# A graph transformer layer: the combine and the routing stages joined into one batched stage that writes the output itself

**Profiler page.** The page is one execution under the profiler, slowest core; times in us unless marked ns, Lnnn a source line. Parts: engine busy times, 40 slices in busy tenths (PEclk is TensorE's granted clock), DMA queues, the critical chain, the costliest instruction groups (busy, mean ns, idle before and its releaser), DMA issues. The chain is left out here.

```text
span 2455.4 us, 46626 instructions
## 1 busy us (share of the span) xinstructions
PE 1987.3 (81%) x11608; PEld 1654.3 (67%) x11608; DVE 1716.7 (70%) x4626; ACT 1022.3 (42%) x2218; POOL 1422.9 (58%) x1318
## 2 busy tenths in 40 slices
PE   5999658998989898989897984001999999999993
PEld 4888546666666666666664773001999999999992
DVE  4888568788777888877875776112777777777772
ACT  2555223333333333333332332221666666566662
POOL 1333167777777777777773342771566556556652
PEclk9999868888788888887887555555999999999996
DMA  6222356667666667666764552224777777777776
GB/s 193 90 90 88 100 152 193 195 190 196 194 190 193 195 195 194 195 192 193 194 187 122 165 166 76 95 102 142 213 224 209 202 217 220 207 205 220 218 203 182
DMA packets 250851, 429.50 MB, mean 175 GB/s; under 512 B 48136, under 2 KB 170864, under 8 KB 250568
## 3 DMA queue, kind: packets, MB, share of 16 engines
q1 hardware_dynamic: 183960, 264.90, 33.8%
q0 software_dynamic: 66864, 164.30, 25.6%
HBM read 355.94 MB, written 79.84 MB: 177 GB/s over the span
## 5 line engine op out<-in xcount | busy, mean ns | idle before, releaser
L609 POOL DMA_INDIRECT edge_G<-node_table,edge_idx x784 | 749.2, 956 | 283.3 <-issue 243.8
L873 PE MATMUL edge_O<-edge_G,edge_oh 128*128 128x264 f32 x1568 | 480.2, 470 | 0.0
L873 PEld LDWEIGHTS edge_O<-edge_G,edge_oh 128*128 128x128 f32 x1568 | 359.1, 236 | 77.4 <-issue 0.5
L1572 POOL TENSOR_TENSOR ffn_w_low<-ffn_w_whole,ffn_w_high 128x1536 fp32r<-128x1536 f32 x55 | 193.4, 3517 | 294.5 <-ACT ffn_w_high L1754 294.5
L837 PE MATMUL edge_R<-edge_erw,edge_oht 128*128 128x32 f32 x1582 | 226.5, 300 | 88.8 <-ACT edge_oht L772 88.5
L837 PEld LDWEIGHTS edge_R<-edge_erw,edge_oht 128*128 128x128 f32 x1582 | 218.8, 220 | 110.5 <-issue 87.7
L799 ACT ACTIVATE edge_weights<-edge_q 128x56 f32<-128x56 f32 x112 | 24.8, 221 | 621.1 <-DVE edge_q L702 621.1
L1588 POOL DMA_INDIRECT running_output<-ffn_y,ffn_tags x108 | 231.8, 2146 | 24.9 <-issue 23.8
L1644 DVE TENSOR_TENSOR ffn_w_low<-ffn_w_whole,ffn_w_high 128x1408 fp32r<-128x1408 f32 x110 | 195.2, 1775 | 57.6 <-ACT ffn_w_high L1754 57.6
L1754 ACT ACTIVATE ffn_w_high<-ffn_w_whole 128x1408 fp32r<-128x1408 f32 x165 | 233.0, 1412 | 2.7 <-DMA ffn_w_whole<-in_w13T 1.9
L717 DVE TENSOR_TENSOR edge_G<-edge_G,edge_weights 128x1792 f32<-128x1792 f32 x112 | 225.6, 2014 | 0.2 <-ACT edge_weights L799 0.2
(11 more groups left out here) (322 smaller groups left out, 5834.6 us busy)
## 6 DMA issues: line engine op xcount, KB each, us to landing
ffn_w_whole<-in_w13T SPq DMA_DIRECT2D x112, 704.0 KB, 5.9
edge_dstb<-in_dst_cols SPq DMA_DIRECT2D x114, 448.0 KB
ffn_w_whole<-in_w2T SPq DMA_DIRECT2D x56, 768.0 KB, 6.3
aggregate<-edge_osum SPq DMA_DIRECT2D x112, 132.0 KB, 2.3
ffn_xr<-rows_by_expert SPq DMA_DIRECT2D x56, 258.0 KB, 2.7
edge_G<-node_table,edge_idx POOLq DMA_INDIRECT x784
node_table<-proj_proj POOLq DMA_DIRECT2D x50, 144.0 KB, 2.1
aggregate<-zeros SPq DMA_DIRECT2D x1, 6600.0 KB
```

The source lines that it names most:

```text
L609: pool.indirect_dma_start(G[:, b, t, :], None, table, bass.IndirectOffsetOnAxis(idx[:, b, t:t + 1], 0)).then_inc(gathered[b], 16)
L873: pe.matmul(pO[c][:, 0:AGG], oh[:, c, t, :], G[:, b, t, 0:AGG], start=(t == 0), stop=False)
L1572: pool.tensor_tensor(w_low[2][:, b, :, :], w_whole[2][:, b, :, :], w_high[2][:, b, :, :].bitcast(F32), ALU.subtract).then_inc(w_low_ok[2], 1)
```

**Timings so far.**

| stretch of the span | us, read to about 5 us | PE / DVE / POOL busy within it |
|---|---|---|
| project and mix, edges | 0 to 1340 | PE 92% (100 to 300) and 91% (420 to 1300) |
| combine | 1340 to 1507 | 97% / 78% / 39% at 1420 to 1440, clock 0.50 |
| route: choice and ranks | 1507 to 1542 | one after the other, on DVE |
| route: rows sent | 1542 to 1673 | 0% / 15% / 76% |
| table of blocks, regions cleared, first loads | 1673 to 1704 | under 60% on DVE, else idle |
| experts | 1704 to 2424 | 96% / 75% / 60% |
| copy to the output | 2427 to 2455 | 0%; DMA share 0.72 to 0.77 |

**Reference program.**

```python
xn = _layernorm(x)
x = x + gnn(xn, edge_attr_16, edge_attr_4, ..., src, dst) + mix(xn, w_qkv, w_out, b_out)   # gnn: sums of weighted messages / sums of weights
flat = _layernorm(x)
logits = flat @ router_w.T
probs = softmax(logits)
topk_probs, topk_idx = top_k(probs, 2)
topk_probs = topk_probs / (sum(topk_probs) + 1e-09)
gates = einsum('nk,nke->ne', topk_probs, one_hot(topk_idx, 8))
h = silu(einsum('nc,ehc->neh', flat, w1)) * einsum('nc,ehc->neh', flat, w3)
y = einsum('neh,ech->nec', h, w2)
x = x + einsum('ne,nec->nc', gates, y)
```

**Patch.**

- x plus bias is made on GpSimd in the first stage, for every tile, and stored to a tensor in device memory; `combine` no longer loads x.
- `combine` and `route` become one stage, `combine_and_route`, written out without a loop, over 10 batches of 5 tiles. Each transfer of it covers 5 tiles. VectorE writes the graph part to PSUM, and adds x plus bias to it from there.
- The routing goes batch by batch: 23 small VectorE operations (5 tiles x 8 experts each), placed at five points of each tile's work, two batches behind. The experts are chosen on the logits, the ranks within a batch come from six TensorE products, and a running base per expert carries the ranks from batch to batch. The rows of each batch are sent while later batches are computed.
- ScalarE normalises x2 straight into both copies of the row that is sent; the normalised rows are not kept for all nodes.
- x2 is stored to the output itself, and the experts add to the output; `finish` is gone. Rows of padding are left out by a bounds check.
- The table of blocks and the clearing of the ends of the regions move to the end of the new stage. In `experts`, the low part of the second weight is made in two halves, at other places of VectorE's order.

```diff
+    xb_d = nc.dram_tensor("biased_rows", [NP, DIM], F32).ap()
...
+            def biased_rows(i, b):
+
+                pool.wait_ge(x_in[b], 16 * i + 16)
+                pool.wait_ge(biased_stored[b], 16 * i)
+                pool.tensor_tensor(xb[:, b, :], xt[:, b, :], bias[:, :], ALU.add).then_inc(biased[b], 1)
+                pool.wait_ge(biased[b], i + 1)
+                hold(pool)
+                pool.dma_start(xb_d[ds((2 * i + b) * P, P), :], xb[:, b, :]).then_inc(biased_stored[b], 16)
+
+            pool.wait_ge(bias_in, 16)
+            biased_rows(0, 0)
+            biased_rows(0, 1)
+
+            @turns(pool, TURNS, last=True)
             def _(i):
                 for b in range(2):
                     t = 2 * i + b
+                    if exists(i, b, 2):
+                        biased_rows(*other(i, b, 2))
...
-            combine(nc, x, xnT_d, agg_d, mix, b_out, router, ident, eps_col, zeros, total_d, xn, logits)
-            route(nc, xn, logits, sent_d, counts)
-        experts(nc, sent_d, counts, w13T, w2T, ident, zeros, total_d)
-        finish(nc, total_d, out)
+        block_table = outer.enter_context(nc.sbuf_tensor("block_table", [1, 2, NBLK + 2], I32))
+        turns_i = outer.enter_context(nc.sbuf_tensor("filled_turns", [1, 2], I32))
+        combine_and_route(nc, xnT_d, agg_d, mix, router, ident, eps_col, zeros, xb_d, sent_d, block_table, turns_i, out)
+        experts(nc, sent_d, block_table, turns_i, w13T, w2T, ident, out)
...
+        pm, pT, pl, pr, rden_bank = [ps("m0"), ps("m1"), ps("m2")], [ps("T0"), ps("T1")], ps("l"), ps("rank"), ps("graph")
+        gr = rden_bank[:, 2 * T * GHEADS:2 * T * GHEADS + DIM]
+        logits = pl[:, 0:T * E].rearrange("p (t e) -> p t e", e=E)
+        ranks = pr[:, 0:(T + 1) * E].rearrange("p (t e) -> p t e", e=E)
...
+            def load(j):
+                p = j % LB
+                if j >= LB:
+                    sp.wait_ge(gr_ok, T * (j - LB + 1))
+                    hold(sp)
+                sp.dma_start(ag[:, p, :, :], tiles_of(agg_d, j)).then_inc(agg_in[p], 16)
+                if j >= LB:
+                    sp.wait_ge(mixed, T * (j - LB + 1))
+                    hold(sp)
+                    sp.wait_ge(xa_ok, T * (j - LB + 1))
+                    hold(sp)
+                sp.dma_start(xT[:, p, :, :], xnT_d[j * T:(j + 1) * T, :, :].rearrange("t p n -> p t n")).then_inc(rows_in[p], 16)
+                sp.dma_start(xb[:, p, :, :], tiles_of(xb_d, j)).then_inc(rows_in[p], 16)
...
+                    sp.dma_start(tiles_of(out, j), x2[:, j % 2, :, :]).then_inc(stored[j % 2], 16)
...
+            for j in range(NB):
+                r = j % RB
+                pool.wait_ge(route_step, after(j, SLOTS))
+                hold(pool)
+                for t in range(T):
                     for k in range(2):
-
-                        pool.indirect_dma_start(sent_d, bass.IndirectOffsetOnAxis(slot_now[:, b, k:k + 1], 0), rows[:, b, k, :], None,
-                                                bounds_check=E * CAP - 1, oob_is_err=False).then_inc(sent[b], 16)
-            for b in range(RB):
-                pool.wait_ge(sent[b], 32 * (NT // RB))
+                        pool.indirect_dma_start(sent_d, bass.IndirectOffsetOnAxis(slot_i[:, r, k, t:t + 1], 0), rows[:, r, t, k, :], None,
+                                                bounds_check=E * CAP - 1, oob_is_err=False).then_inc(sent[r], 16)
...
+            def graph_part(n):
+                j, t = divmod(n, T)
+                dve.wait_ge(rden_ok, j + 1)
+                inverse = rden_of(j)[:, t * GHEADS:(t + 1) * GHEADS].rearrange("p (h o) -> p h o", o=1).to_broadcast([P, GHEADS, GDIM])
+                dve.tensor_tensor(gr.rearrange("p (h d) -> p h d", h=GHEADS),
+                                  ag[:, j % LB, t, 0:DIM].rearrange("p (h d) -> p h d", h=GHEADS), inverse, ALU.mult).then_inc(gr_ok, 1)
+
+            def add_biased(n):
+                j, t = divmod(n, T)
+                dve.wait_ge(gr_ok, n + 1)
+                dve.wait_ge(rows_in[j % LB], 32 * (j // LB) + 32)
+                dve.tensor_tensor(xa[:, n % 2, :], gr, xb[:, j % LB, t, :], ALU.add).then_inc(xa_ok, 1)
+
+            def add_rows(n):
+                j, t = divmod(n, T)
+                dve.wait_ge(xa_ok, n + 1)
+                dve.wait_ge(mixed, n + 1)
+                if t == 0 and j >= 2:
+                    dve.wait_ge(stored[j % 2], 16 * (j // 2))
+                    dve.wait_ge(rows_ok, T * (j - 1))
+                dve.tensor_tensor(x2[:, j % 2, t, :], xa[:, n % 2, :], pm[n % 3][:, 0:DIM], ALU.add).then_inc(x2_ok, 1)
...
+                elif k == CHOSEN:
+                    ins = dve.tensor_tensor(taken[:, 0:T, :], chosen[:, 0, :, :], chosen[:, 1, :, :], ALU.add)
+                elif k == 12:
+                    dve.wait_ge(exp_ok, j + 1)
+                    ins = dve.tensor_reduce(tile_sum[:, :], ex[:, :, 0:E], AX.X, ALU.add)
...
+            def route_slot(n, i):
+
+                j, k = divmod(5 * (n - 2 * T - 1) + i, 5 * T)
+                if 0 <= j < NB and k < OPS:
+                    route(j, k)
...
+            for n in range(NT + 2 * T + 1):
+                j, t = divmod(n, T)
+                tile, normal = n < NT, t == 1 and 1 <= j <= NB
+                if tile:
+                    add_rows(n)
+                route_slot(n, 0)
+                if normal:
+                    inverse_deviations(j - 1)
+                if tile:
+                    moments(n)
+                route_slot(n, 1)
+                if normal:
+                    negated_means(j - 1)
+                if n + 1 < NT:
+                    graph_part(n + 1)
+                route_slot(n, 2)
+                if tile:
+                    gather_moments(n)
+                route_slot(n, 3)
+                if n + 1 < NT:
+                    add_biased(n + 1)
+                if t == 2 and j + 1 < NB:
+                    weight_sums(j + 1)
+                if t == 3 and j + 1 < NB:
+                    inverse_sums(j + 1)
+                route_slot(n, 4)
...
+            def normalise(n):
+                j, t = divmod(n, T)
+                if t == 0:
+                    act.wait_ge(shift_ok, j + 1)
+                    if j >= RB:
+                        act.wait_ge(sent[j % RB], 32 * T * (j // RB))
+                act.activation(rows[:, j % RB, t, :, 0:DIM], x2[:, j % 2, t:t + 1, :].to_broadcast([P, 2, DIM]), ACT.Identity,
+                               bias=shift_by[:, j % 2, t:t + 1], scale=rs[:, j % 2, t:t + 1]).then_inc(rows_ok, 1)
...
+            def rank(j):
+
+                pe.wait_ge(route_step, after(j, CHOSEN))
+                every = taken[:, :, :].rearrange("p t e -> p (t e)")
+                pe.matmul(pr[:, 0:(T + 1) * E], upper[:, :], every, start=True, stop=False, skip_group_check=True)
+                for s in range(1, T + 1):
+                    last = pe.matmul(pr[:, s * E:(T + 1) * E], ones[:, :], every[:, 0:(T + 1 - s) * E], start=False, stop=(s == T), skip_group_check=True)
+                last.then_inc(ranked, 1)
...
-                        pool.indirect_dma_start(total_d, bass.IndirectOffsetOnAxis(tags[:, b, tt, 0:1].bitcast(I32), 0),
-                                                y[:, b, tt, :], None, compute_op=ALU.add).then_inc(stored[b], 16)
+                        pool.indirect_dma_start(out, bass.IndirectOffsetOnAxis(tags[:, b, tt, 0:1].bitcast(I32), 0), y[:, b, tt, :], None,
+                                                bounds_check=NODES - 1, oob_is_err=False, compute_op=ALU.add).then_inc(stored[b], 16)
...
-            def low_weights(i, b, j):
+            def low_weights(i, b, j, k0=0, k1=KC):
 
                 dve.wait_ge(w_high_ok[j], 2 * i + b + 1)
-                dve.tensor_tensor(w_low[j][:, b, :, :], w_whole[j][:, b, :, :], w_high[j][:, b, :, :].bitcast(F32),
-                                  ALU.subtract).then_inc(w_low_ok[j], 1)
+                low = dve.tensor_tensor(w_low[j][:, b, k0:k1, :], w_whole[j][:, b, k0:k1, :], w_high[j][:, b, k0:k1, :].bitcast(F32), ALU.subtract)
+                if k1 == KC:
+                    low.then_inc(w_low_ok[j], 1)
...
+                        if g == 2:
+                            low_weights(*after, 1, 1, 2)
...
+                        if g == 0:
+                            low_weights(*after, 0)
+                        if g == 1:
+                            low_weights(*after, 1, 0, 1)
...
-def finish(nc, total_d, out):
-    with ExitStack() as ctx:
-        sb, ps, sem, sems, hold = tools(nc, ctx, "fin")
-        copied = sem("copied")
-        block = ctx.enter_context(nc.Block())
-
-        @block.sync
-        def _(sp):
-            rows = [a.rearrange("n d -> (n d)").rearrange("(p m) -> p m", p=P) for a in (out, total_d[0:NODES, :])]
-            sp.dma_start(rows[0], rows[1]).then_inc(copied, 16)
-            sp.wait_ge(copied, 16)
```

(150 more changed lines are left out.)

448 lines of the change are left out of this document (186 added, 262 removed).

**Outcome.** Run time went down by 7.8%.

The changed kernel takes 2263.86 us (median of 4 runs, 2260.96 to 2264.32) where the kernel before takes 2454.14 us beside it: a ratio of 0.922, with a 95% interval of 0.92 to 0.924. That is 190 us less; 172 us were forecast. The profiled execution took 2263.49 us, with a span of 2261.9 us and a mean granted clock of 0.888.

The account below looks back on a forecast made before the run. Combine was taken as bound by TensorE at the lower clock, the sending by GpSimd's queue. Savings of 130 + 19 + 26 us less 3 us gave 172 us off, 2281 us predicted, range 2256 to 2310.

Parts of the forecast that it names:

- The direction: Whole kernel: the change makes it faster, chance 0.98; same 0.01, slower 0.01.
- the three large savings: Savings forecast: 130 us in combine and route, 19 us in block table and clearing, 26 us from dropping the final copy.
- TensorE at the full clock and VectorE at 2.9 us a tile: New stage: alternative case with VectorE setting the tile time, giving 2260 us in all; no chance of its own given.
- the rows are sent while the tiles are computed: New stage: sending hides under the tiles except for the last batch, 15 us; part of 130 us saved in combine and route.
- The last copy: End of the kernel: copying the result to the output goes, 6.4 MB at 247 GB/s, 26 us saved.
- The table of blocks and the clearing of the regions: Between sending and experts: this work runs beside the last sending, saving some 19 of 31 us.
- a tile of combine is held by TensorE at the lower clock: Combine before: TensorE, 19.48 of 20 us busy at clock 0.50, limits a tile to about 3.1 us; new stage 3.3 us.
- VectorE needs 2.9 us a tile, just less than TensorE: New stage: VectorE loses normalisation and a wait, gains 4.6 small operations of about 0.18 us, near 2.9 us a tile.
- 16.5 us for a batch of tiles and 12.7 us for its sends: New stage: a batch's tiles take longer than its ten rows' transfers, so sending hides except for the last batch.
- 203 for the stage and 12 behind it: New stage 203 us: 5 first loads, 165 tiles, 18 last routing, 15 last sending; behind it, table and clearing work left over.
- 3 us for the sums on GpSimd in the first stage: First stage: making biased rows on GpSimd, 0.74 us a tile on an engine with room, costs 3 us.
- The expert stage: Expert stage: left as it is, within 5 us.

**Why the prediction was right, and where its steps missed.**

The forecast was 172 us less (2281 us, with a range of 2256 to 2310); measured were 190 us less, 2263.86 us, inside the range. The direction and the three large savings stood. The limit of a tile was wrong, and the sizes of four terms were off. That the time still fell within the range is in part luck: a tile was forecast 1.0 us too long, 50 us over all tiles, but the new stage, with what stands behind it up to the experts, came out only 27 us shorter than forecast, because the sends then set its length. A loss in the first stage that was put too small took some of that back. An alternative that the prediction named, TensorE at the full clock and VectorE at 2.9 us a tile, gave 2260 us, but its tile was too long as well.

**The main cause: the rows are sent while the tiles are computed.** Before, 100 indirect transfers of GpSimd, 1.29 us apart, ran for 127.7 us with TensorE idle, after all tiles and all routing. In the changed kernel the same 127.7 us begin when the first batch has its slots. With the changed kernel's sends held back until the last batch was routed, it took 2363.04 us (one run) in place of 2263.86: the overlap is worth 99 us of the 190. Neither side slows the other: apart, the sends took 127.1 us and the tiles 112.8, together 127.7 and 113.4. The prediction had right that the two overlap, and wrong which of them is the longer, as said below. Faster tiles, and routing laid between them, are the next largest part: with the sends held back it was still 145.1 us from the stage's first load to its first send, where it was 199.6 us before.

**The last copy.** It was forecast at 26 us, 6.4 MB at 247 GB/s. The kernel before, with x2 and the experts' rows put straight into the output and no last copy, took 27 us less (2426.66 against 2453.71 us), and in the changed kernel the stretch behind the experts' last transpose fell from 47.3 to 23.2 us. Right.

**The table of blocks and the clearing of the regions.** Forecast 19 us, since they would run beside the last sending. From the last row sent to the experts' first transpose it was 38.9 us before and 16.6 us after, 22.3 us less; the clearing now starts at 1494.4 us, 25 us ahead of the last send. Right, a little small.

**Wrong: a tile of combine is held by TensorE at the lower clock, and a tile of the new stage takes 3.3 us.** The new stage took 2.31 us a tile. The step failed where it took a busy share of 97% at a granted clock of 0.50 (1.2 GHz) for the limit. The trace before already had the answer in the next window:

```profile
1420.00:1440.00 20.00, 19.48 (x64) 15.99 (x63) 15.68 (x57) 6.61 (x26) 7.87 (x13) 0.50 0.53 159
1440.00:1460.00 20.00, 14.53 (x64) 11.91 (x63) 14.79 (x57) 7.16 (x27) 8.59 (x14) 0.76 0.55 170
```

At 0.50 and at 0.76 the same 64 TensorE records pass in 20 us (the first number of each engine is its busy time, the last three are clock, DMA share and GB/s). Only the busy time falls, to 14.53 us. An engine whose rate doesn't follow its own clock is not the limit, though at 0.50 it was close to one: 19.48 us for the 6.25 tiles of that window are 3.1 us a tile, an estimate. What was, shows in the timeline of before (start, duration, what, and in brackets the idle time before it):

```profile
1427.48 0.73 POOL L1225 TENSOR_TENSOR comb_xb<-comb_x,comb_bias 128x256 f32<-128x256 f32 x1
...
1428.33 0.43 DVE L1251 TENSOR_TENSOR comb_xa<-comb_gr,comb_xb 128x256 f32<-128x256 f32 x1 [0.57 <-POOL comb_xb L1225]
1428.67 0.41 DVE L1286 TENSOR_SCALAR comb_xn<-comb_x,comb_mv,comb_rs 128x256 f32<-128x256 f32 x1
...
1429.02 0.42 DVE L1266 TENSOR_TENSOR comb_x<-comb_xa,comb_m 128x256 f32<-128x256 f32 x1
...
1430.12 0.56 POOL L1227 DMA_DIRECT2D running_output<-comb_x  x1 [1.90 <-DVE comb_x L1266]
...
1430.69 0.74 POOL L1225 TENSOR_TENSOR comb_xb<-comb_x,comb_bias 128x256 f32<-128x256 f32 x1
```

It is a ring of 3.21 us: GpSimd's sum, VectorE's addition of it, the normalisation of the tile before (which stands next in VectorE's order), x2, and GpSimd's store of x2, behind which alone the next sum can start. GpSimd is busy 8 of 20 us and still sets the pace with VectorE. With GpSimd's sum moved from combine to the first stage and nothing else changed in combine, a tile took 2.81 us in place of 3.20, with the same TensorE work: 72 of its records passed in 20 us at a clock of 0.67, where before 64 passed at 0.76. The change breaks the ring by making the biased rows in the first stage and by storing through the other queue. The rest of it (batched loads, sums of weights for five tiles at once, the normalisation on ScalarE) takes another 0.5 us off each tile; no run takes these apart. The 2.31 us also needed a higher clock than the forecast assumed, by the estimate of 3.1 us above, and no run holds the clock down to show by how much.

**Wrong: VectorE needs 2.9 us a tile, just less than TensorE.** The sum added mean durations of small operations, about 0.18 us each. In the stage they cost less, as the timeline of the changed kernel shows for one tile:

```profile
1403.84 0.43 DVE L1362 BATCH_NORM_STATS2 mid_stats<-mid_x 128x6 f32<-128x256 f32 x1
1404.18 0.18 DVE L1388 TENSOR_TENSOR mid_shifted<-mid_l,mid_tile_max 128x40 f32<-128x40 f32 x1
1404.28 0.15 DVE L1375 SCALAR_TENSOR_TENSOR mid_shift_by<-mid_mv,mid_rs 128x5 f32<-128x5 f32 x1
1404.35 0.42 DVE L1341 TENSOR_TENSOR mid_graph<-mid_agg,mid_graph 128x256 f32<-128x256 f32 x1
1404.68 0.19 DVE L1390 SCALAR_TENSOR_TENSOR mid_key<-mid_shifted,mid_order 128x40 f32<-128x40 f32 x1
1404.80 0.18 DVE L1367 BATCH_NORM_AGGREGATE mid_mv<-mid_stats 128x2 f32<-128x6 f32 x1
```

An operation of 0.43 us is followed 0.34 us after its start, one of 0.18 us after 0.10 us: the records overlap by about 0.08 us where one doesn't wait for the other's result. Five routing operations per tile, laid between the tile's own, so cost 0.10 to 0.12 us each. The prediction also left out that VectorE's reciprocals and clamps are done once for five tiles now. How much of the difference each of the two makes was not measured.

**Missed: with tiles that fast, the sending becomes the limit.** The forecast had 16.5 us for a batch of tiles and 12.7 us for its sends, with the last batch's sends left over. Measured are 11.6 us a batch (5 x 2.31) and 12.9 us for its ten sends, so the queue is hardly ever empty after the first batch: GpSimd then waited for VectorE about a microsecond in all. The stage's length is the 44 us to the first send, plus 127.7 us, plus 16.6 us to the experts' first transpose: 188 us, where 215 us were forecast for the same stretches (203 for the stage and 12 behind it). With 12.4 us of VectorE additions put into the last 30 tiles, the tile loop grew by 6 us and the sends' span by 0.7 us. So part of the tiles' speed-up buys nothing in this stage. The first 16 tiles still count, since the first batch's slots are ready only when those are through (the 16th x2 starts at 1389.3 us, the first send at 1391.8): they are most of the 44 us.

**Too small: 3 us for the sums on GpSimd in the first stage.** They cost 10 us of the stage's tiles (245.9 in place of 235.9 us), on an engine that had room. What they slow is VectorE: its subtraction of two tiles in SBUF went from 416 to 614 ns on average, while its operations with one input there kept their times (the moments of x took 420 and 418 ns). Where the two meet, in the trace of the changed kernel:

```profile
106.87 0.75 POOL L229 TENSOR_TENSOR proj_xb<-proj_x,proj_bias 128x256 f32<-128x256 f32 x1
...
107.10 0.81 DVE L276 TENSOR_TENSOR proj_xT_low<-proj_xT,proj_xT_high 128x256 fp32r<-128x256 f32 x1
```

The subtraction that starts inside GpSimd's sum takes 0.81 us and ends 0.29 us behind it. With GpSimd adding 8 of the 256 columns and storing the whole row all the same, it took 430 ns and the tiles spanned 236.3 us, so it is the sum and not the stores. The Trainium skill has a rule for such a pair in "SBUF — State Buffer", section "Who interferes with whom": a VectorE instruction with two SBUF inputs contends with a GpSimd instruction that reads SBUF. The trace agrees, with 416 ns alone and 0.81 us in a collision.

**The expert stage: forecast unchanged, measured 0.6 us less, which is luck.** Two effects nearly cancel in the changed kernel's trace. The second weight's low part, made in halves at other places of VectorE's order, shortens a block from 12.97 to about 12.76 us (from one subtraction on GpSimd to the next): the experts' transposes span 692.1 us in place of 703.2 in the trace of the changed kernel with the 12.4 us of additions, which has no such collisions as those below. The new order is the part of the edit to this stage that is left for it: with direct output alone it took 704.5 us, and no run has the new order alone. Against it stands a collision. Below is a copy of 128x4 numbers on VectorE (min/median/max in ns, first and last start in us), first in the changed kernel and then in the one with the additions, and then one such copy beside GpSimd's work:

```profile
L1739 DVE COPY ffn_tags<-ffn_xr x55: 160/170/3393, 1538.5 to 2245.2; 128x4 int32<-128x4 int32 x55
```

```profile
L1741 DVE COPY ffn_tags<-ffn_xr x55: 160/170/175, 1537.9 to 2234.0; 128x4 int32<-128x4 int32 x55
```

```profile
1600.48 3.50 POOL L1696 TENSOR_TENSOR ffn_w_low<-ffn_w_whole,ffn_w_high 128x1536 fp32r<-128x1536 f32 x1 [5.55 <-ACT ffn_w_high L1832]
...
1601.51 2.50 DVE L1739 COPY ffn_tags<-ffn_xr 128x4 int32<-128x4 int32 x1 [1.30 <-DMA out_x<-ffn_y,ffn_tags]
```

Four copies of the changed kernel's trace, between 1585 and 1635 us, take 2.50 to 3.39 us in place of 0.17. Each starts inside a subtraction of GpSimd and ends 0.02 or 0.03 us behind it. Those four blocks take 15.06 us each, 9.2 us more in all, which is most of the 10.5 us between the two traces.

The terms together, in spans: 9.1 us lost ahead of the stage, 155.6 us saved to the first send, 22.3 us behind the last, 0.6 us in the experts and 24.1 us at the end, 193.5 us. The stages ahead also differ by several us between executions with the same instructions, so the 9.1 us are rougher than the 10 us read within the first stage. Moving the sum of x and bias out of combine is measured by itself as well: the kernel before with that edit alone took 2440.12 us in place of 2453.71 (a ratio of 0.9949); its trace, of a run of 2447.97 us, has 11 us lost ahead of combine and 19 us won in it.

**What to carry to other kernels.**

Before an engine at 97% busy is taken for the limit, two windows at different granted clocks should be compared: if as many of its instructions pass in both, it isn't the limit at either, and the ring of waits is to be looked for, even through an engine that is 40% busy. When a serial stage (here 127.7 us of indirect sends) is moved under another, the length of both together is the longer of the two plus the head start that the first item needs; work should be taken from the longer, and speed in the other is worth something only in the head start. A sum moved to an idle GpSimd is to be charged to VectorE's operations with two SBUF inputs, not to GpSimd.

**What the runs showed of the hardware that was not expected.**

- Indirect transfers of 128 rows of 1,032 bytes were issued 1.28 to 1.29 us apart: 127.1 us for 100 with nothing but the sends running for most of that time (a DMA share of 0.35 from 1500 to 1600 us), and 127.7 us beside loads and stores that brought the DMA share to 0.98. The queue on GpSimd, not the DMA engines, set their rate.
- The granted clock did not set the pace of the slower combine: it was 0.50 in five of its eight windows of 20 us and 0.76 in three, at 3.20 us a tile. It was 0.67 to 0.93 from 1360 to 1500 us when GpSimd's sum was taken out (2.81 us a tile), and 0.78 to 1.00 from 1360 to 1470 us over the new stage's tiles (2.31 us). Why it was granted so is not settled by these runs.
- A copy of 128x4 numbers on VectorE that starts while GpSimd subtracts two tiles in SBUF (3.50 us for 128x1536) ends only with that subtraction: 2.50 to 3.39 us in place of 0.17, four times in the changed kernel's trace, and 2.35 to 3.24 us three times in the trace with the sends held back. In the blocks without a collision the copy starts 0.24 us ahead of the subtraction (1645.41 and 1645.66 us). What first puts it behind was not tried. It stays open, and with it how many of the runs without a trace lost these 9 us.
